# One block for the token and the expert phase, with rank and slots first in the last steps

### Which function is being tuned?

```python
x = x + xattn(layernorm(x), ctx)          # 64 sequences of 64, 16 heads of 16
xf = layernorm(x)
scores = softmax(xf @ gate_w.T)
tw, ti = top_k(scores, 4); tw = tw / tw.sum(-1)
rg, ru = xf @ Rg.T, xf @ Ru.T             # 256 -> 128 each
for e in range(32):                        # low-rank expert, inner width 176
    g = silu(rg @ Ug[e].T @ Cg[e].T)
    u = ru @ Uu[e].T @ Cu[e].T
    y += we[:, e, None] * ((g * u) @ Rd.T @ Ud[e].T @ Cd[e].T)
sh = (silu(xf @ s_Rg.T @ s_Ug.T @ s_Cg.T) * (xf @ s_Ru.T @ s_Uu.T @ s_Cu.T)) @ s_Rd.T @ s_Ud.T @ s_Cd.T
x = x + y + sh
```

### What does the change do?

Both phases stand in one block, and the barrier between them is gone. In its place SyncE and TensorE wait for `table_done`, GpSimd waits for `counts_done` ahead of its fillings, and SyncE waits for all scatters ahead of its first expert load; GpSimd's own wait for them is dropped. In the last static steps (from step 34 of 38) the rank matmuls, `rank_keep` and `slot_rows` come first, and GpSimd issues a tile's four scatters in one piece. The shared expert's weights are loaded at step 7 (LEAD - 1) and not at step 32, and their products are made in step 34 and not after the last step. Of the 32 fillings GpSimd issues 24, two in each of its first 12 steps, and SyncE 8, one a step from step 8 on; before, each issued 16, one a step.

The diff, without the lines that only change their indentation, and cut to its core:

```diff
+        table_done, counts_done = sem("table_done"), sem("counts_done")
+        sc_out = sems("sc_out")
+        block = ctx.enter_context(nc.Block())
@@ SyncE, token phase
-                        if at_step(s, TILES):
+                    if at_step(s, LEAD - 1):
                             sp.dma_start(sraw[:, :], a["sraw"]).then_inc(ld_shared, 16)
...
@@ TensorE, token phase
                     def rank(s, ph):
                         i, b = s - 5, (ph - 5) % 2
...
+                        pe.wait_ge(on_done, s - 3 if drain else s - 2)
                         pe.wait_ge(member_done, i + 1)
...
                     def p_times_v(s, ph):
...
+                    if isinstance(s, int) and s >= TILES + 2:
+                        pe.wait_ge(free_done, s - 3)
+                    elif live(s - 6, TILES):
                             pe.wait_ge(free_done, s - 4)
...
+                def shared_products():
+                    pe.wait_ge(ssub_done, TILES)
+                    pe.wait_ge(v_done, TILES)
+                    pe.wait_ge(kb_done, TILES)
+                    pe.wait_ge(ld_shared, 4 * 16)
...
                     def body(s, ph):
...
+                    drain = isinstance(s, int) and s >= TILES + 2
+                    if drain and s > TILES + 2:
+                        rank(s, ph)
                         x_turn(s, ph)
                         down_product(s, ph)
                         qk_turn(s, ph)
                         p_turn(s, ph, 0)
+                    if at_step(s, TILES + 2):
+                        rank(s, ph)
                         q_in(s, ph)
...
+                    if not drain:
                         rank(s, ph)
                         project(s, ph)
+                    if at_step(s, TILES + 2):
+                        shared_products()
@@ GpSimd, token phase
+                def drain(s, ph):
+                    residual_bias(s, ph)
+                    if live(s - 6, TILES):
+                        ready(s - 6)
+                        scatter(s, ph, 0, TOPK)
+                    rstd_2(s, ph)
...
                     run(pool, body)
-                    for k in range(2):
-                        pool.wait_ge(sc_out[k], 16 * TOPK * TILES // 2)
@@ VectorE, token phase
                         dve.wait_ge(rgu_done, i + 1)
+                    if not (isinstance(s, int) and s >= TILES + 2):
                         rank_keep(s, ph)
...
+                    drain = isinstance(s, int) and s >= TILES + 2
+                    if drain:
+                        rank_keep(s, ph)
+                        slot_rows(s, ph)
                         norm1_stats(s, ph)
...
                         gate_top(s, ph)
-                        if not live(s - 4, TILES):
-                            rank_keep(s, ph)
                         residual(s, ph)
                         choose(s, ph)
                         gate_weights(s, ph)
                         norm2(s, ph)
+                    if not drain:
                         slot_rows(s, ph)
...
-                    nc.vector.tensor_copy(counts[:, :], free[0:1, :])
+                nc.vector.tensor_copy(counts[:, :], free[0:1, :]).then_inc(counts_done, 1)
...
+                nc.vector.tensor_copy(sdown_w[:, :], bank03[:, 2, 0:DIM])
+                dve.wait_ge(found_psum, 1)
+                nc.vector.tensor_copy(
+                    table[:, :, LOOK:LOOK + FULL],
+                    bank6[0:1, 0:2 * P].rearrange("p (c t) -> p c t", c=2)).then_inc(table_done, 1)
@@ expert phase
+            SP_TAILS = AHEAD
-            with nc.Block() as block:
@@ SyncE
                     def expert(s, ph):
-                        fill_tail(sp, mybir.EngineType.SP, s, 0)
                         i, b = s, ph % AHEAD
                         if live(i, N):
+                        if at_step(s, 0):
+                            sp.wait_ge(table_done, 1)
                             if b % RING == 0:
                                 first[0] = entries(mybir.EngineType.SP, table[:, 1, :], i + LOOK, RING,
...
+                        if at_step(s, 0):
+                            for k in range(2):
+                                sp.wait_ge(sc_out[k], 16 * TOPK * TILES // 2)
...
                             sp.dma_start(xg[:, b, :], xs_d[bass.ds(first[0][b % RING], P), :]).then_inc(ld_xg[b], 16)
+                    if isinstance(s, int) and AHEAD <= s < AHEAD + SP_TAILS:
+                        fill_tail(sp, mybir.EngineType.SP, s - AHEAD)
@@ TensorE
                     def expert(s, ph):
+                    if at_step(s, 0):
+                        pe.wait_ge(table_done, 1)
@@ GpSimd
                     def expert(s, ph):
-                        fill_tail(pool, mybir.EngineType.Pool, s, EXPERTS // 2)
+                    if at_step(s, 0):
+                        pool.wait_ge(counts_done, 1)
+                    if isinstance(s, int) and s < (EXPERTS - SP_TAILS) // 2:
+                        for k in range(2):
+                            fill_tail(pool, mybir.EngineType.Pool, SP_TAILS + 2 * s + k)
```

More of the change, by code:

```diff
@@ L250, in build @@
             down_ps = bank6[:, 0:DIM]
[L252 removed]
+            ld_x, ld_ctx, ld_xres, v2_in, st_x1, st_x2t = (
                 [asem(f"{n}{k}") for k in range(2)]
[L254 removed]
+                for n in ("ld_x", "ld_ctx", "ld_xres", "v2_in", "st_x1", "st_x2t"))
             ld_raw = [asem(f"ld_raw{k}") for k in range(2)]
@@ new lines, in _, with residual_bias, rstd_2, ready @@
+            @block.gpsimd
+            def _(pool):
+                def residual_bias(s, ph):
+                    i, b = s - 3, (ph - 3) % 2
+                    if live(i, TILES):
+                        if past(i, 2):
+                            pool.wait_ge(x1_done, i - 1)
+                        if at_step(s, 3):
+                            pool.wait_ge(bo_done, 1)
+                        pool.wait_ge(ld_xres[b], landed(i, 2, b))
+                        nc.gpsimd.tensor_tensor(xrb[:, b, :], xres[:, b, :], bo[:, :], ALU.add).then_inc(xrb_done, 1)
+                def rstd_2(s, ph):
+                    i, b = s - 3, (ph - 3) % 2
+                    if live(i, TILES):
+                        pool.wait_ge(ln2_ve, i + 1)
+                        nc.gpsimd.tensor_tensor(rstd2[:, b, :], mean2[:, b, 1:2], mhalf[:, 0:1], ALU.pow)\
+                            .then_inc(ln2_rstd, 1)
+                def drain(s, ph):
[4 more added lines that the diff above has]
+                    rstd_2(s, ph)
+                def ready(i):
+                    pool.wait_ge(rows_done, i + 1)
+                    pool.wait_ge(sloti_done, i + 1)
+                def scatter(s, ph, first, last):
+                    i, b = s - 6, ph % 2
+                    if not live(i, TILES):
+                        return
+                    for k in range(first, last):
+                        nc.gpsimd.indirect_dma_start(
+                            xs_d, bass.IndirectOffsetOnAxis(sloti[:, b, k:k + 1], 0), rgu[:, b, k, :], None)\
+                            .then_inc(sc_out[b], 16)
+                def body(s, ph):
+                    if isinstance(s, int) and s >= TILES + 2:
+                        drain(s, ph)
+                        return
+                    i = s - 6
+                    if live(i, TILES):
+                        pool.wait_ge(rows_done, i + 1)
+                        pool.wait_ge(sloti_done, i + 1)
+                    i, b = s, ph % 2
+                    if live(i, TILES):
+                        pool.wait_ge(preset, 3)
+                        pool.wait_ge(ln1_ve, i + 1)
+                        nc.gpsimd.tensor_tensor(rstd1[:, b, :], mean1[:, b, 1:2], mhalf[:, 0:1], ALU.pow)\
+                            .then_inc(ln1_rstd, 1)
+                    scatter(s, ph, 0, 1)
+                    i, b = s - 1, (ph - 1) % 2
+                    if live(i, TILES):
+                        pool.wait_ge(msq_done, i + 1)
+                        nc.gpsimd.tensor_tensor(rqk[:, b, :], ssq[:, b, :], mhalf[:, :], ALU.pow).then_inc(rqk_done, 1)
+                    residual_bias(s, ph)
+                    scatter(s, ph, 1, TOPK)
+                    rstd_2(s, ph)
+                run(pool, body)
@@ L1083, in build, with fill_tail @@
             free_row = {}
[L1085 to L1090 removed]
+            SP_TAILS = AHEAD
+            def fill_tail(eng, engine, e):
+                if e % GROUP == 0:
+                    free_row[engine] = entries(engine, counts, e, GROUP, DUMP - P,
                                                "a region's base and at most TOKENS tokens")
[L1092 to L1093 removed]
+                dst = xs_d[bass.ds(free_row[engine][e % GROUP], P), :].rearrange("(a b) d -> a (b d)", a=16)
+                eng.dma_start(dst, a["tails"][e]).then_inc(tail_out[engine], 16)
             def run_experts(eng, body):
@@ new lines, in _, with expert, combine @@
+            @block.sync
+            def _(sp):
+                first = [None]
```

(173 more changed lines are left out.)

1586 lines of the change are left out of this document (682 added, 904 removed).

### What does the profiler show before the change?

The page is one execution under the profiler, slowest core; times in us unless marked ns, Lnnn a source line. Parts: engine busy times, 40 slices in busy tenths (PEclk is TensorE's granted clock), DMA queues, the critical chain, the costliest instruction groups (busy, mean ns, idle before and its releaser), DMA issues.

```text
span 857.6 us, 22217 instructions
## 1 busy us (share of the span) xinstructions
PE 774.5 (90%) x6030; PEld 639.4 (75%) x6031; DVE 590.3 (69%) x2018; ACT 470.1 (55%) x1410; POOL 487.2 (57%) x692
## 2 busy tenths in 40 slices
PE   4899999999999999636999999999999999999995
PEld 2566666666666766415989989998998998988984
DVE  2578888888888888542656656665665665558886
ACT  2678888888888888313444444444444443332331
POOL 0126666666666666453655555555555556566775
PEclk9999999999999999857999999999999999999998
DMA  6345555555555556637634443443444342687775
GB/s 195 102 124 172 173 172 171 171 178 176 189 184 179 179 181 195 218 129 229 197 123 128 130 129 123 129 129 122 129 129 129 123 142 79 207 252 229 253 253 174
DMA packets 101890, 142.02 MB, mean 166 GB/s; under 512 B 16171, under 2 KB 83043, under 8 KB 101219
## 3 DMA queue, kind: packets, MB, share of 16 engines
q1 hardware_dynamic: 87523, 101.71, 40.3%
q0 software_dynamic: 14336, 39.94, 13.1%
HBM read 86.73 MB, written 58.82 MB: 170 GB/s over the span
## 4 chain that ended last, share of the span: by engine, by line
PE 41%; DMA 4%; issue 4%; DVE 2%; POOL 2%; SPq 1%; POOLq 0%; ACT 0%; DVEq 0%
PE bank L1196 9%; PE bank L1204 8%; PE bank L1218 6%; PE bank L1220 6%; PE bank L1211 4%; PE bank L1229 4%; DMA got<-yt_d 2%; DVE acc L1394 2%; DMA x2t<-xn2t_d 1%; PE bank L1267 1%; POOL scaled L1330 1%; PE bank L1247 1%; PE bank L1258 1%; PE bank L1254 1%; POOL part L1336 1%
## 5 line engine op out<-in xcount | busy, mean ns | idle before, releaser
L1319 POOL DMA_INDIRECT yt_d<-yo,name_i x160 | 157.9, 987 | 29.3 <-issue 20.3
L723 POOL DMA_INDIRECT xs_d<-rgu,sloti x128 | 128.5, 1004 | 41.6 <-issue 31.6
L1364 DVE TENSOR_TENSOR h<-bank,gated 128x176 f32<-128x176 f32 x160 | 54.6, 341 | 88.9 <-ACT gated L1282 88.9
L1196 PE MATMUL bank<-down_w,rdt 128*128 x320 | 97.6, 387 | 18.2 <-issue 17.1
L1204 PEld LDWEIGHTS bank<-ht,rd_w 88*128 88x128 f32 x640 | 96.5, 191 | 8.4 <-issue 0.4
L1278 ACT ACTIVATE rdt<-bank 128x128 f32<-128x128 f32 x160 | 44.3, 277 | 103.0 <-PE bank L1204 102.9
L1282 ACT ACTIVATE gated<-bank 128x176 f32<-128x176 f32 x160 | 50.7, 317 | 87.6 <-PE bank L1220 87.6
L1204 PE MATMUL bank<-ht,rd_w 88*128 88x128 f32 x640 | 97.6, 274 | 0.0
L1317 POOL TENSOR_TENSOR fence<-ones 128x1 f32<-128x1 f32 x160 | 29.5, 184 | 118.0 <-DVE name_i L1354 117.8
L1353 DVE COPY yo<-bank 128x256 f32<-128x256 f32 x160 | 67.2, 420 | 24.3 <-PE bank L1196 24.3
L1359 DVE COPY ht<-bank 88x256 f32<-88x256 f32 x160 | 67.3, 421 | 21.8 <-PE bank L1211 12.5
(11 more groups left out here) (163 smaller groups left out, 1933.4 us busy)
## 6 DMA issues: line engine op xcount, KB each, us to landing
xg<-xs_d SPq DMA_DIRECT2D x160, 128.5 KB, 2.1
got<-yt_d SPq DMA_DIRECT2D x32, 512.0 KB, 4.2
raw<-in_raw SPq DMA_DIRECT2D x32, 496.0 KB
v<-v SPq DMA_DIRECT2D x128, 34.0 KB, 2.1
xs_d<-in_spare SPq DMA_DIRECT2D x4, 1028.0 KB, 7.2
xin<-in_x SPq DMA_DIRECT2D x32, 128.0 KB
ctxt<-in_ctxt SPq DMA_DIRECT2D x32, 128.0 KB
xres<-in_x SPq DMA_DIRECT2D x32, 128.0 KB
```

Of the source, the lines that this page charges most:

```text
L723: nc.gpsimd.indirect_dma_start(xs_d, bass.IndirectOffsetOnAxis(sloti[:, b, k:k + 1], 0), rgu[:, b, k, :], None)\
L1196: nc.tensor.matmul(y_ps[b], rdt[:, b, :], weight(down_w, DOWN), start=True, stop=True)\
L1319: nc.gpsimd.indirect_dma_start(yt_d, bass.IndirectOffsetOnAxis(name_i[:, b, :], 0), yo[:, b, :], None)\
```

### How long did it take before?

| | us |
|---|---|
| median of 3 runs | 858.23 (856.89 to 860.76) |
| the profiled execution | 859.32 |
| its span | 857.6 |
| PE busy | 774.5 (90%) |
| DVE busy | 590.3 (69%) |
| POOL busy | 487.2 (57%) |
| ACT busy | 470.1 (55%) |

### What did the forecast say?

Bound by a chain, not TensorE: last slots, scatters, landing, barrier, table reads, first expert load. 858.2 - 3.4 - 2.6 - 1.5 + 0.5 = 851.2 us, range 846.5 to 855.5.

### Faster or slower?

The kernel now needs 0.84% less time.

The change makes the kernel faster by 0.8%: 851.18 us (848.29 to 854.02, 4 runs) against 858.88 us (856.89 to 860.76, 4 runs) for the kernel before, a ratio of 0.9916 with a 95% interval of 0.9889 to 0.9943. The profiled execution of the kernel after, at 854.02 us, was the slowest of its four; its span is 852.3 us.

What follows compares the result with a forecast made beforehand.

Steps and rivals of the forecast that it cites:

- The three gains: Less GpSimd waiting in the token phase's end 3.4 us, a shorter path to the first expert load 2.6, faster first loads 1.5.
- The last steps: End of the token phase: with rank and slots first, GpSimd no longer waits for slot numbers, 3.4 us gained.
- both waits of GpSimd for slot numbers: GpSimd's waits for two tiles' slot numbers, cast at a step's end, 1.97 and 1.46 us, both expected gone.
- the last tile's rows: Last tile needs tile 29's scatters landed, 3.2 us; claimed to still fit under tile 30's four scatters.
- The charge: 0.5 us added for 24 GpSimd fillings overlapping the first loads and shared weights moved to step 7, where TensorE is full.
- The hand-over: From last scatter landed to first expert load: table reads, barrier and one filling leave the path, 2.6 us gained.
- the landing of the last scatter: Last token scatter ends at 381.80 and, by the same 3.2 us as tile 29's, lands near 385.0.
- The ramp: First expert loads: without fillings between them, 1.5 us back; the second load had taken 4.66 us.
- That the terms add: Whole kernel: gains of 3.4, 2.6 and 1.5 us and a 0.5 us cost were simply summed to 851.2 us.
- That nothing is lost or multiplied later: Expert steps after 400 us and the combine keep their pace, so the gain reaches the end unchanged.
- The way to slower: VectorE held on landings and early shared products lengthen the drain; GpSimd's 24 fillings hold first loads at 4.66 us or more.
- 863 us: Whole-kernel time if the drain lengthens and fillings hold the first loads; chance of slower 0.05.

### Why the total came out and the sum did not

**The main cause.** The kernel is faster because the first expert tiles reach TensorE sooner once the last token scatter is issued: without a barrier SyncE has read its table before the scatters have landed, waits for their landing alone, and its first loads have no fillings between them. From the start of the last token scatter to the ninth expert tile's gating product it took 29.52 us before and 23.36 us after, 6.2 us less. With the barrier and the old fillings put back, and all else as after, this took 29.13 us, and the kernel 855.08 us beside 856.3 us for the kernel before (ratio 0.9982, interval 0.9960 to 1.0004): hardly anything of the gain was left. A second cause, smaller and less sure, is the token phase's last steps, 2.6 us in the pair of traces. With the old order of these steps and the late loading of the shared weights both put back, the kernel still was 0.6% faster than before (850.51 against 856.3 us); the kernel that keeps the new order and the early loading, but has barrier and old fillings, was not clear of the kernel before.

In what follows, stretches are differences of starts in a trace: tile 29's sum (VectorE's statistics of its residual sum), the last token scatter, the first expert load and the ninth product (the gating product of the ninth expert tile). Eight kernels have a trace: the kernel before, the kernel after, four with one part of the change put back (barrier, old order of the last steps, old fillings, late loading of the shared weights), and two with two of them put back.

**The time, 851.2 us forecast and 851.18 measured.** The agreement to the hundredth is luck. The three gains were forecast at 3.4, 2.6 and 1.5 us and came at 2.6, 3.9 and 2.3 in the pair of traces, so 8.8 and not 7.5 us. The medians differ by 7.7 us where 7.0 was forecast, and the kernel before came at 858.88 us and not at the 858.2 of the forecast.

**The last steps, forecast at 3.4 us.** The forecast took both waits of GpSimd for slot numbers, 1.97 and 1.46 us, as gone in full. They are gone, but it gave 2.1 us by the last scatter's start in the span, and 2.6 against tile 29. In that measure the scatters of tile 29 came 1.9 us sooner and those of tile 30 gained 1.2 more, since 0.30 us between two scatters stays; the last tile lost 0.5. The step that failed is that the last tile's rows, held by the landing of tile 29's scatters, still fit under the next four scatters: GpSimd waited 0.82 us for them, 0.52 more than the usual 0.30. That landing was forecast at 3.2 us behind the last of tile 29's scatters and took 4.4 (369.06 to 373.47 us in the chain of waits). In all eight traces the copy that waits for it starts 7.0 to 8.5 us after SyncE issued a copy of 1,028 KB of spare rows, but 2.6 to 5.1 us behind tile 29's last scatter: the landing follows the spare rows more closely than the scatters. No run took the spare rows away.

Nor is a wait's length what its removal is worth. With the old order alone put back, the first wait stood again with 2.05 us, yet the scatter behind it came 23.34 us after tile 29's sum, and 23.46 in the kernel after. In its place the new order has GpSimd do tile 31's part of the normalisation first, with 0.97 us of waiting for VectorE. The last scatter came 37.33 us after tile 29's sum with the old order alone, 37.96 with the change whole, 37.02 with only the late loading of the shared weights put back, and 39.78 with both, where both waits stood again with 1.97 and 1.10 us.

That either part makes up for the other is not isolated from TensorE's clock. From tile 29's sum to tile 30's it took 9.2 us in the three traces with a mean granted clock of 1.00, 10.8, 11.3 and 11.9 us where that was 0.84 to 0.86, and 12.1 and 12.3 where it was 0.72. The old order alone had 1.00, both put back 0.86. Late weights, with which the DMA queues moved 471 to 487 GB/s between 340 and 342 us (before, and with the weights alone put back) and not 190 to 228, may add to it: all three traces with them have the lower clock, and two of the five with early ones. Those two are the kernel after itself and, at 0.72 and 12.1 us, the kernel with barrier and old fillings. Between that one and the kernel before, at the same 0.72, the last steps differ by 1.4 us (39.14 and 40.53) and not by 2.6.

I had charged 0.5 us for the early weights and the extra traffic together. The charge did not show as such: the early weights cost nothing in the last steps of any trace, and the fillings queued ahead of the first load are counted in the ramp below.

**The hand-over, forecast at 2.6 us.** It gave 3.9: from the last scatter's start to the first load 6.76 us before, 2.86 after. The step that failed is the landing of the last scatter, taken as 3.2 us after its issue ended, like tile 29's. It was 1.7 us: the chain of waits has 2.64 us from start to landing, of which 0.96 is the issue (2.6 to 2.9 us in the four traces without a barrier whose chain shows it). The copy of spare rows was in flight beside tile 29's scatters and not beside the last one, which may be the difference. So 1.5 us were booked as landing that were barrier: with the barrier alone put back, it and the table read behind it held the first load by 2.8 us. The Trainium skill, DMA: Bandwidth & Descriptors, section "Anatomy of one DMA — SWDGE (gpsimd) path", puts a DMA at about 2.0 us fixed plus its bytes over 436 GB/s, most of the fixed part being the receipt that the last byte has landed; for one scatter of 128 rows of 1,028 bytes that makes an estimate of 2.3 us, and the trace's 2.64 us is close to it.

**The ramp, forecast at 1.5 us.** It gave 2.3 (22.76 to 20.50 us from the first load to the ninth product). With the old fillings alone put back it was 22.50 us, 1.0 to 2.0 more than in the four traces with the new fillings and no barrier (20.50 to 21.46). The second load, 4.66 us from issue to landing before, took 3.94. With the barrier kept and the new fillings the stretch is shorter still, 19.73 us: there the first turn came 2.09 us after the first load, and 3.08 to 4.54 us after it in the four, where GpSimd queued fillings while SyncE still waited for the scatters. The clock is not what made the difference: from the first turn to the ninth product it was 0.82 on average before and 0.79 after.

**That the terms add.** That was the unspoken step, and it failed. With the barrier alone put back, the stretch from the last scatter to the ninth product is 25.40 us; with the old fillings alone, 25.33; with neither, 23.36 to 24.54 (mean 23.9); with both, 29.13. The two prices, 1.5 and 1.4 us over that mean, would add to 26.8. The times say the same: the ratio to the kernel before was 0.9907 and 0.9933 with one of the two put back, 0.9916 with neither, and 0.9982 with both. The rest is in two places, read from the traces. SyncE's own first filling, with the read of its address, costs 1.1 us ahead of the first load behind a barrier (6.81 against 5.67 us) and nothing without one (2.83 against 2.86), as it then runs under the landing. And a barrier keeps GpSimd's fillings from getting ahead of the loads, which shortens the ramp by 0.8 to 1.7 us (19.73 against 20.50 to 21.46), but only where SyncE issues no fillings of its own between them (22.32 and 22.76 with a barrier, 22.50 without).

**That nothing is lost or multiplied later.** This is right for the expert phase: 311.4 to 311.6 us from the ninth tile to the last in all eight traces. The profiled execution of the kernel after lost 2.8 us in the combine, but the six other changed kernels, with that same code, took 134.3 to 136.3 us in it.

**The way to slower.** The forecast's way to slower was that VectorE, held early on landings, and the shared products lengthen the last steps, and that GpSimd's fillings hold the first loads. VectorE was held, 3.35 us at the cast of the last slots, but the table behind it was ready at 379.3 us, 2.1 us before the last scatter had landed. Tile 31's sum did come later, 21.6 us after tile 29's and not 19.65 (20.5 in the three further traces of the same token phase), and GpSimd's part of its normalisation stands ahead of tile 29's scatters; these scatters still came sooner. So this way was partly walked, and the time stayed below that of before. Its 863 us was not added up from terms.

**What stays open.** The last steps vary from one execution to the next: the four traces with the same token phase took 36.36, 36.84, 37.96 and 39.14 us in it. So the 2.6 us of one pair of traces is uncertain by about as much. That order and weights stand in for each other rests on one trace each (37.33 and 37.02 us, against 39.78 and 40.53 with both as before), with the clock as a rival, while one trace with both parts of the change took 39.14. The times lean the same way: a ratio of 0.9940 (0.9923 to 0.9956) with both put back, against 0.9899 (0.9871 to 0.9927) with the old order alone and 0.9886 (0.9859 to 0.9913) with the late loading alone, but the first two intervals overlap. Whether the four kernels with one part undone differ from the kernel after at all can't be told from their intervals, which overlap.

### What carries over to other kernels?

Price a barrier between two phases by what each engine could do meanwhile: here the barrier with the table read behind it cost 2.8 us to the first load, and a filling issued ahead of that load another 1.1 us, which runs free under the last landing once the barrier is gone. Do not add the prices of parts that shorten the same wait; ask for each whether its removal still pays when the other is there, and test by undoing groups, because undoing one part at a time showed at most 1 us of a gain of 8.7. Do not price a wait by its length either: one of 2.05 us stood again in a kernel that was no slower for it. When background transfers are allowed to start earlier, keep them behind the first loads of the next phase: with fillings queued ahead, the first turn came 3.08 to 4.54 us after its load, and 2.09 us where both started together.

### What did the runs show that was not expected?

TensorE's clock in the last steps differs between executions of the same code. In the windows below, of the kernel with the barrier put back and of the kernel after, whose token phase is the same (columns: busy us and instructions of PE, PEld, DVE, ACT and POOL, the granted clock, DMA share, GB/s), the first has full clock, 2.4 GHz, in both and falls only after 352 us, and the second falls to about half, 1.2 GHz, at 344 us:

```profile
342.00:344.00 2.00, 1.04 (x10) 0.66 (x10) 1.22 (x5) 1.88 (x5) 0.88 (x2) 1.00 0.73 218
344.00:346.00 2.00, 2.00 (x49) 1.47 (x48) 1.06 (x2) 1.95 (x7) 1.01 (x1) 1.00 0.27 84
```

```profile
342.00:344.00 2.00, 0.66 (x4) 0.42 (x4) 1.26 (x6) 2.00 (x6) 1.31 (x2) 1.00 0.90 302
344.00:346.00 2.00, 1.95 (x18) 1.06 (x18) 0.46 (x2) 1.61 (x7) 0.57 (x1) 0.52 0.15 40
```

PE was busy 0.66 of 2 us just before it fell, and 1.04 in the trace where it did not fall; but over 340 to 344 us PE was busy alike in both, 1.95 us where the clock fell and 1.90 where it did not. The traces do not settle why one fell. The chain there stretches with it: in the trace of the kernel after the four matmuls of L529, the product that makes a tile's `rg`, `ru` and gate scores, took 2.29 us at half clock and 1.24 us at full clock. Tile 31's residual sum came at 362.36 us after and at 359.96 before, later although the tile before it was earlier: the granted clock between the two sums was 0.68 after and 1.00 before. One trace thus gives the length of the last steps only to 1 or 2 us.
